# Layer 0's front and recurrence by halves of the tokens, with paired stack rows and new instruction orders

### Which function is being tuned?

```python
x = L0_attn_x
xn = _layernorm(x, axis=-1)
# layer 0's s
xp = xn @ Wx.T
Bm, Cm = xp[..., :N], xp[..., N:2 * N]          # N = 16
delta = jax.nn.softplus(xp[..., 2 * N:])
A = -jnp.exp(A_log)
def step(h, inp):
    dt, bt, ct, xt = inp
    dA = jnp.exp(dt[:, None, :] * A[None, :, None])
    h = dA * h + dt[:, None, :] * bt[:, :, None] * xt[:, None, :]
    y = jnp.einsum('bnh,bn->bh', h, ct) + D * xt
    return (h, y)
s = y @ Wout.T
# layer 0's ffn: attention block, then the experts
scores = jnp.einsum('bhqd,bhkd->bhqk', q, k) / hd ** 0.5
attn = jax.nn.softmax(jnp.where(causal, scores, -jnp.inf), axis=-1)
a = o @ Wo + bo + x
h2 = _ln(a, ln2_g, ln2_b)
mid = jax.nn.gelu(jnp.einsum('bsd,edf->bsef', h2, e_w1) + e_b1, approximate=False)
moe = jnp.einsum('bse,bsed->bsd', w, jnp.einsum('bsef,efd->bsed', mid, e_w2) + e_b2)
x = x + s * _silu(moe + a)
# layer 1
xn = _layernorm(x, axis=-1)
scores = jnp.einsum('bhnd,bhnod->bhno', q, K_all) * scale + pos_bias.T[None, :, None, :]
s = (softmax(scores) . V_all) * gate @ Wout.T + bout
g = _silu(_L1_ffn_ref(xn, router_w, expert_w1, expert_w2))
x = x + s * g
```

### Which lines change?

Layer 0's keys and queries are projected, split and written by halves of 256 tokens, and the statistics of the first norm are finished by halves. The stack has the same rows in another order: one transfer fills two parts' rows (128 KB), so a half has 6 transfers instead of 12, in both layers; the stack lies half by half. The scores of the second half's maxima read all 512 keys in every tile. The recurrence goes by halves of the tokens, two states in one step: eight steps for the first half, eight for the second, and the state at the first half's end is kept in `carry`; exponentials, scans and additions are then two instructions of 256 columns each, and the multiplications by B and C one of 2 x 256. Layer 0's result is formed for each half when its eight steps are done. All five orders are new; the matmuls for the bias rows (`bias:5`) stand behind the first scores, and ScalarE's order has 21 `table` steps instead of 17.

```diff
-Q_PARTS = ((0, 1, 3), (2, 4), (5,))
-K_PARTS = ((0, 2, 5), (1, 4), (3,))
+Q_PARTS = ((2, (0, 0)), (1, (0, 1)), (0, (1, 2)))
+K_PARTS = ((0, (0, 0)), (1, (1, 1)), (2, (0, 2)))
 ROWS = 8
-TOP_HIGH, TOP_LOW = 6, 7
+TOP_HIGH, TOP_LOW = ROWS // 2 - 1, ROWS - 1
...
     "SP": """
...
+        x:0 x:1 front:1 rows bias:0 rest part:0,0,1,0 part:0,0,1,1 part:0,1,1,0 stk:0,0,1,0 part:0,0,1,2 part:0,1,1,1
+        stk:0,0,1,1 stk:0,1,1,0 stk:0,0,1,2 stk:0,1,1,1 bcw bcl:0 bcl:1 bcl:2 bcl:3 part:0,1,1,2 stk:0,1,1,2
+        weights:0,0 weights:0,1 weights:0,2 weights:0,3 bcl:4 weights:0,4 weights:0,5 weights:0,6 bias:6 weights:0,7
+        bcl:5 bcl:6 bcl:7 bcl:8 bcl:9 bcl:10 bcl:11 bcl:12 bcl:13 bcl:14 bcl:15 bias:7,0 bias:7,1 bias:7,2 bias:7,3
+        weights:1,0 weights:1,1 weights:1,2 part:1,0,1,0 part:1,0,0,0 part:1,0,0,1 part:1,0,1,1 part:1,0,0,2
...
     "PE": """
-        bvec turnhh:0@4 turnhh:1@0 projv:0,0 kproj:0@0 qproj:0 turnx:0 bc@4 delta@2 projv:0,1 bias:5,0@4 bias:5,1@3
-        max:0,0@0 max:0,1@6 max:0,2@2 max:0,3@0 max:0,4@6 turn:0,0,0 max:0,5@2 max:0,6@0 turn:0,0,1 unit:0,0@6
...
+        bvec turnhh:0@4 turnhh:1@0 kproj:0@2 projv:0,0 qproj:0 kproj:1@0 turnx:0 qproj:1 bc@4 delta@0 projv:0,1
+        max:0,0@2 max:0,1@6 max:0,2@0 max:0,3@2 max:0,4@6 max:0,5@0 max:0,6@2 turn:0,0,0 max:0,7@6 turn:0,0,1
+        unit:0,0@0 unit:0,1@2 turn:0,0,2 unit:0,2@0 unit:0,3@6 pv:0,0@4 turn:0,0,3 unit:0,4@0 pv:0,1@2 unit:0,5@6
+        bias:5,0@4 out:0,0,0 unit:0,6@0 unit:0,7@2 max:0,8@6 out:0,0,1 max:0,9@0 pv:0,2@4 bias:5,1@2 max:0,10@6
+        pv:0,3@4 max:0,11@0 max:0,12@2 max:0,13@6 max:0,14@0 max:0,15@2 turn:0,1,0 max:0,16@6 out:0,0,2 unit:0,8@0
+        unit:0,9@2 out:0,0,3 unit:0,10@0 unit:0,11@6 pv:0,4@4 max:0,17@0 turn:0,1,1 max:0,18@2 max:0,19@6 pv:0,5
+        unit:0,12@0 max:0,20@2 flatT:0,0 unit:0,13@6 max:0,21@0 turn:0,1,2 unit:0,14@2 unit:0,15@6 pv:0,6@4 attout:0,0
...
     "ACT": """
-        front:0 table:1 pads:0 pads:1 rates turnhh:0 turnhh:1 norm qk:0 turnx:0 part:0,0,0,0 kmid:0 qmid:0 bc
-        part:0,0,0,1 stk:0,0,0,0,0 stk:0,0,0,0,1 part:0,0,0,2 stk:0,0,0,0,2 stk:0,1,0,0,0 stk:0,0,0,1,0 bias:1
-        stk:0,1,0,0,1 stk:0,0,0,1,1 stk:0,0,0,2,0 bias:3 delta stk:0,1,0,2,0 stk:0,1,0,1,0 stk:0,1,0,0,2 stk:0,1,0,1,1
-        dA:0 dA:1 dA:2 dA:3 turn:0,0,0 turn:0,0,1 unit:0,0 unit:0,1 dA:4 turn:0,0,2 unit:0,2 unit:0,3 unit:0,4 dA:5
...
+        front:0 table:1 pads:0 pads:1 rates turnhh:0 norm turnhh:1 qk:0,0 kmid:0,0 qk:0,1 part:0,0,0,0 qmid:0,0
+        kmid:0,1 part:0,0,0,1 turnx:0 part:0,0,0,2 stk:0,0,0,0 qmid:0,1 stk:0,0,0,1 part:0,1,0,0 stk:0,0,0,2 delta
+        part:0,1,0,1 stk:0,1,0,0 part:0,1,0,2 bc dA:0 dA:1 dA:2 bias:1 stk:0,1,0,1 stk:0,1,0,2 dA:3 turn:0,0,0
+        turn:0,0,1 unit:0,0 bias:3 unit:0,1 turn:0,0,2 unit:0,2 unit:0,3 osb:0,0,0 dA:4 unit:0,4 turn:0,0,3 unit:0,5
+        osb:0,0,1 dA:5 unit:0,6 unit:0,7 osb:0,0,2 osb:0,0,3 turn:0,1,0 unit:0,8 unit:0,9 unit:0,10 unit:0,11
+        turn:0,1,1 osb:0,1,0 unit:0,12 flatT:0,0 unit:0,13 turn:0,1,2 unit:0,14 unit:0,15 dA:6 unit:0,16 osb:0,1,1
+        unit:0,17 unit:0,18 unit:0,19 attnorm:0 turn:0,1,3 dA:7 osb:0,1,2 turnh:0 unit:0,20 unit:0,21 dA:8 unit:0,22
+        unit:0,23 dA:9 table:2 mm1:0,0,0 mm1:0,0,1 mm1:0,0,2 mm1:0,0,3 table:0 rexp:0,0 table:2 mm1:0,0,4 osb:0,1,3
+        mm1:0,0,5 mm1:0,0,6 mm1:0,0,7 mm1:0,0,8 mm1:0,0,9 mm1:0,0,10 table:0 dA:10 wT:0 table:2 mm1:0,0,11 mm1:0,0,12
+        mm1:0,0,13 mm1:0,0,14 mm1:0,0,15 mm1:0,0,16 mm1:0,0,17 mm1:0,0,18 mm1:0,0,19 mm1:0,0,20 mm1:0,0,21 mm1:0,0,22
+        mm1:0,0,23 table:0 dA:11 table:2 mm1:0,0,24 mm1:0,0,25 mm1:0,0,26 mm1:0,0,27 mm1:0,0,28 table:0 dA:12
+        flatT:0,1 dA:13 dA:14 dA:15 table:2 mm1:0,0,29 sout:0 attnorm:1 mm1:0,0,30 mm1:0,0,31 turnh:1 mm1:0,1,0
+        mm1:0,1,1 mm1:0,1,2 mm1:0,1,3 mm1:0,1,4 mm1:0,1,5 mm1:0,1,6 mm1:0,1,7 upd:0,0 mm1:0,1,8 mm1:0,1,9 table:0
+        rexp:0,1 table:2 mm1:0,1,10 mm1:0,1,11 mm1:0,1,12 mm1:0,1,13 mm1:0,1,14 mm1:0,1,15 mm1:0,1,16 mm1:0,1,17
+        mm1:0,1,18 mm1:0,1,19 mm1:0,1,20 wT:1 mm1:0,1,21 mm1:0,1,22 mm1:0,1,23 turnx:1,0 mm1:0,1,24 gate:0 qk:1,0
+        qmid:1,0 sout:1 kmid:1,0 mm1:0,1,25 mm1:0,1,26 table:0 rexp:1,0 table:2 mm1:1,0,0 mm1:0,1,27 mm1:0,1,28
+        mm1:0,1,29 mm1:0,1,30 mm1:1,0,1 mm1:1,0,2 mm1:0,1,31 mm1:1,0,3 mm1:1,0,4 table:0 exp1:0 exp1:1 exp1:2 tp:0
...
     "DVE": """
-        zeros bvec norm:0,0 norm:0,1 norm:1 hh:0 hh:1 norm:2 rates projv:0,0 qhead:0 kres:0 qk:0 bias:12 q2:0
-        projv:0,1 bias:2 bias:4 dt bias:5,0 bias:5,1 max:0,0 max:0,1 max:0,2 max:0,3 max:0,4 stB:0 max:0,5 scan:0
-        stB:1 max:0,6 scan:1 stB:2 stC:0 max:0,7 max:0,8 stC:1 max:0,9 max:0,10 scan:2 out:0,0,0 stB:3 max:0,11
...
+        zeros bvec norm:0,0 norm:0,1 norm:1,0 norm:1,1 hh:0 rates hh:1 norm:2 projv:0,0 kres:0,0 qhead:0,0 qk:0,0
+        kres:0,1 q2:0,0 qhead:0,1 qk:0,1 q2:0,1 bias:12 projv:0,1 dt max:0,0 max:0,1 max:0,2 max:0,3 max:0,4 max:0,5
+        max:0,6 bias:2 max:0,7 stB:0 stB:1 scan:0 bias:4 scan:1 stC:0 out:0,0,0 bias:5,0 max:0,8 max:0,9 bias:5,1
+        max:0,10 max:0,11 max:0,12 out:0,0,1 max:0,13 max:0,14 max:0,15 out:0,0,2 max:0,16 stB:2 stB:3 out:0,0,3 stC:1
+        max:0,17 max:0,18 max:0,19 max:0,20 scan:2 max:0,21 stC:2 attout:0,0 max:0,22 max:0,23 out:0,1,0 scan:3 stB:4
+        stB:5 scan:4 stC:3 scan:5 route:0,0 stC:4 stC:5 stB:6 out:0,1,1 stB:7 scan:6 scan:7 stC:6 out:0,1,2 wts:0,0
...
-        keys0, queries0 = (stack_words[:, b, :].bitcast(BF16).rearrange("p (t c) -> p t c", t=PAIRS) for b in range(2))
-        keys1 = stack_words[:, 0, :].bitcast(BF16).rearrange("p (t b c) -> p t b c", t=PAIRS, b=HALVES)
+        keys0 = stack_words[:, 0, :].bitcast(BF16).rearrange("p (b t c) -> p b t c", t=PAIRS, b=HALVES)
+        queries0 = stack_words[:, 1, :].bitcast(BF16).rearrange("p (b t c) -> p b t c", t=PAIRS, b=HALVES)
+        keys1 = stack_words[:, 0, :].bitcast(BF16).rearrange("p (b t c) -> p b t c", t=PAIRS, b=HALVES)
         queries1_words = stack_words[:, 1, 0:PAIRS * HALVES * P // 2]
-        queries1 = queries1_words.bitcast(BF16).rearrange("p (t c) -> p t c", t=PAIRS)
-        stack_k, stack_q = (keys0, keys1), (queries0, queries1)
+        queries1 = queries1_words.bitcast(BF16).rearrange("p (b t c) -> p b t c", t=PAIRS, b=HALVES)
...
+        PAIRS_OF_STATES = N // 2
+
+        def states(m):
+
+            return slice(2 * (m % PAIRS_OF_STATES), 2 * (m % PAIRS_OF_STATES) + 2)
+
+        def by_state(ap):
+
+            return ap.rearrange("p (n t) -> p n t", n=2)
...
         def part_out(engine, issue, l, a, qk, part):
 
             engine.wait_ge(((q_head, q_mid, q_last), (k_head, k_mid, k_last))[qk][part][l], a + 1)
             src = (qpart, kpart)[qk][part]
-            if l == 0:
-                issue(scr_parts0[qk, part].rearrange("h p c -> p h c"), src[:].rearrange("p (h c) -> p h c", h=HALVES))\
-                    .then_inc(part_written[qk][part], 16)
-                return
-            if a:
-                engine.wait_ge(part_written[qk][part], 32)
-            issue(part_scr(1, a, qk, part), src[:, (queries(1, a), half(a))[qk]]).then_inc(part_written[qk][part], 16)
-
-        def stack_in(engine, issue, l, a, qk, part, i):
+            if l or a:
+                engine.wait_ge(part_written[qk][part], 16 * (HALVES * l + a))
+            issue(part_scr(l, a, qk, part), src[:, half(a) if qk else queries(l, a)]).then_inc(part_written[qk][part], 16)
+
+        def stack_in(engine, issue, l, a, qk, i):
 
             if l == 0:
                 engine.wait_ge(*((zeroed, 1) if qk else (queries_zero, 1)))
@@ -538,14 +550,14 @@
                 engine.wait_ge(s2_ps[0], len(units[0]))
                 if not qk:
                     engine.wait_ge(queries_clear, 1)
-            engine.wait_ge(part_written[qk][part], 16 * (l * (a + 1) + 1))
-            row = (Q_PARTS, K_PARTS)[qk][part][i]
-            if l == 0:
-                dst = (queries0, keys0)[qk][:, :, half(a)]
-            else:
-                dst = keys1[:, :, 1 - a, :] if qk else queries1[:, :, tile(a)]
-            issue(dst[row:P:ROWS], part_scr(l, a, qk, part).rearrange("(r t) c -> r t c", t=PAIRS))\
-                .then_inc((stacked0, stacked1)[l][a], 16)
+            row, parts = (Q_PARTS, K_PARTS)[qk][i]
+            for part in sorted(set(parts)):
+                engine.wait_ge(part_written[qk][part], 16 * (HALVES * l + a + 1))
+            dst = keys1[:, 1 - a] if qk and l else (queries0, queries1, keys0)[l + 2 * qk][:, a]
+            first, second = (part_scr(l, a, qk, part).rearrange("(r t) c -> r (t c)", t=PAIRS) for part in parts)
+            both_parts = bass.AP(tensor=first.tensor, offset=first.offset,
+                                 ap=[first.ap[0], [second.offset - first.offset, 2], first.ap[1]])
+            issue(dst.rearrange("p t c -> p (t c)")[row:P:ROWS // 2], both_parts).then_inc((stacked0, stacked1)[l][a], 16)
 
...
-                def all_keys():
```

(84 more changed lines are left out.)

237 lines of the change are left out of this document (109 added, 128 removed).

### What does the profiler show before the change?

One profiled execution on the slowest core, in us unless ns is written; L12 is line 12 of the kernel. 1 busy time (PEld: TensorE's weight loads), 2 busy tenths in 40 slices (PEclk: granted clock), 3 DMA queues, 4 the chain that ended last, 5 costly groups with the idle time before them and its releaser, 6 DMA issues.

```text
span 204.2 us, 4526 instructions; the slowest of 8 cores (201.1 to 204.2 us)
## 1 busy us (share of the span) xinstructions
PE 177.0 (87%) x1548; PEld 132.9 (65%) x1548; DVE 153.4 (75%) x395; ACT 137.5 (67%) x250; POOL 63.3 (31%) x86
## 2 busy tenths in 40 slices
PE   1097039999889999999999999999999999999971
PEld 0053012444435467987888987999999898787851
DVE  4527189999989999832699999456848728999953
ACT  4055244585368998997889995612785999896930
POOL 8366800432007966224166534110302000000000
PEclk9999755999969999999999999999999999999996
DMA  5622759999940899996035241378732320000000
GB/s 113 189 69 77 190 147 239 313 260 279 266 161 3 124 166 329 230 352 245 5 104 196 112 142 64 105 148 194 234 84 67 80 67 0 0 5 0 3 16 13
DMA packets 21590, 27.53 MB, mean 135 GB/s; under 512 B 4864, under 2 KB 12936, under 8 KB 21568
## 3 DMA queue, kind: packets, MB, share of 16 engines
q1 hardware_dynamic: 18880, 25.92, 46.7%
q10 hardware_dynamic: 2688, 1.32, 2.5%
HBM read 25.62 MB, written 1.61 MB: 133 GB/s over the span
## 4 chain that ended last, share of the span: by engine, by line
PE 75%; DVE 11%; issue 3%; POOL 3%; ACT 3%; ACTq 2%; DMA 2%; DVEq 0%; POOLq 0%
PE ps L895 20%; PE ps L878 13%; PE ps L882 7%; PE ps L817 7%; PE ps L797 5%; PE ps L750 3%; PE ps L653 3%; DVE maxq L1425 3%; PE ps L785 2%; PE ps L647 2%; PE ps L757 2%; PE ps L740 2%; DMA front<-in_front 2%; ACTq L547 1%; PE ps L764 1%
## 5 line engine op out<-in xcount | busy, mean ns | idle before, releaser
L895 PE MATMUL ps<-w2s,mid 128*128 128x128 f32 x384 | 51.2, 278 | 0.1
L895 PEld LDWEIGHTS ps<-w2s,mid 128*128 128x128 f32 x384 | 47.2, 192 | 3.4 <-issue 2.0
L1251 POOL TENSOR_TENSOR ssm<-ssm 128x512 f32<-128x512 f32 x16 | 25.5, 1596 | 28.8 <-DVE ssm L1507 28.4
L878 PE MATMUL ps<-h2T,w1s 128*128 128x256 f32 x128 | 32.8, 387 | 0.0
L1079 ACT ACTIVATE mid<-ps,rest 128x256 f32<-128x256 f32 x64 | 26.3, 480 | 5.9 <-PE ps L895 3.0
L1425 DVE TENSOR_REDUCE maxq<-ps 128x2 f32<-128x256 f32 (+3 forms) x32 | 24.9, 818 | 1.5 <-PE ps L750 1.4
L1023 ACT ACTIVATE probs_all<-ps 128x768 f32<-128x768 f32 (+1 forms) x24 | 20.4, 880 | 6.5 <-PE ps L785 6.3
L878 PEld LDWEIGHTS ps<-h2T,w1s 128*128 128x128 f32 x128 | 21.7, 190 | 3.6 <-ACT mid L1079 0.5
L971 ACT ACT_TABLE_LOAD x17 | 21.8, 1283 | 1.6 <-PEq L1695 1.3
L1568 DVE SCALAR_TENSOR_TENSOR acc<-ps,wts,acc 128x128 f32<-128x128 f32 x46 | 14.5, 345 | 10.4 <-PE ps L895 8.8
L1501 DVE TENSOR_TENSOR_SCAN ssm<-ssm,bc_mem 128x512 f32<-128x512 f32 x16 | 19.8, 1248 | 0.1
(11 more groups left out here) (203 smaller groups left out, 258.9 us busy)
## 6 DMA issues: line engine op xcount, KB each, us to landing
bc_mem<-scr_bc SPq DMA_DIRECT2D x16, 512.0 KB, 9.4
w1s<-in_w SPq DMA_DIRECT2D x16, 256.0 KB, 7.6
w2s<-in_w SPq DMA_DIRECT2D x16, 256.0 KB, 8.5
bias_kT<-scr SPq DMA_DIRECT2D x4, 1024.0 KB, 16.7
stack_words<-scr_parts SPq DMA_DIRECT2D x24, 64.0 KB, 2.6
stack_words<-scr_parts ACTq DMA_DIRECT2D x12, 64.0 KB, 3.6
rest<-in_rest SPq DMA_DIRECT2D x1, 472.0 KB
scr_parts<-kpart SPq DMA_DIRECT2D x3, 128.0 KB, 2.0
```

The costliest lines, as they stand in the source:

```text
L878: ins = nc.tensor.matmul(ps[:, bank, 0:HW], w1s[:, e, tile(n % FT)], h2T[:, half(a)], start=True, stop=True)
L895: ins = nc.tensor.matmul(ps[:, out_bank(l, a, e), tile(i)], mid[:, m + P * i:m + P * (i + 1)], w2s[:, e, ft, :], start=(ft == 0 and i == 0 ...
L1251: nc.gpsimd.tensor_tensor(y, y, h_buf[:, m % SB, :], ALU.add).then_inc(y_added, 1)
```

### How fast was the old version?

| what | before |
|---|---|
| median of 3 runs | 207.9 us (206.23 to 229.16) |
| the profiled execution's own time | 205.99 us |
| its span on the slowest core | 204.2 us |
| spans of the 8 cores | 201.1 to 204.2 us |
| TensorE busy | 177.0 us (87%), 1548 matmuls |
| VectorE busy | 153.4 us (75%), 395 instructions |
| ScalarE busy | 137.5 us (67%), 250 instructions |
| GpSimd busy | 63.3 us (31%), 86 instructions |
| DMA | 27.53 MB in 21590 packets |

### Did it help?

New time over old: 1.0266, so slower.

| what | before | after |
|---|---|---|
| median of the kernel's runs | 207.36 us (4 runs) | 212.43 us (212.22 to 212.6, 4 runs) |
| ratio of the times | 1 | 1.0266, 95% interval 1.0197 to 1.0335 |
| spans of the 8 cores, profiled run | 201.1 to 204.2 us | 202.3 to 210.8 us |
| TensorE busy, slowest core | 177.0 us | 180.8 us |
| VectorE busy, slowest core | 153.4 us | 162.2 us |

What follows compares the result with a forecast made beforehand. The prediction took TensorE, full from 30 us and nearly so until the tail, as the bound. It summed 7 - 2 - 1 - 1.5 + 1 + 1 = 4.5 us, raised to 5.5 for order savings: 202.4 us, range 196.5 to 208.5.

Steps and rivals of the forecast that it cites:

- the first score starts earlier: Front of the kernel: half projections, fewer stack transfers and later bias rows put the first scores at about 24 us, not 31.
- a score that starts earlier moves everything behind it: From 30 us to the tail: TensorE is full or nearly full, so an earlier score start carries through; 7 us gain.
- The gain of 7 us: Front of the kernel: first scores at about 24 us instead of 31, entered in the sum as 7 us.
- what is given back: Score stretch: bias rows 1.2 to 2.4 us on TensorE, second-half scores about 1 us, bias steps added to VectorE, ScalarE's extra work.
- The number of stack transfers: Front: the change halves the number of stack transfers, part of the 7 us earlier first scores; no size of its own.
- ScalarE's cost: Score stretch: four more 1283 ns table loads and two short exponentials per long one; 1 to 2 us reaches TensorE, counted 1.5.
- The 1 us back from layer 1's tail: Layer 1's tail: the earlier first half of layer 0's result fills it a little, 1 us gained.
- The clock term: Half-clock stretch until after 35 us: a shorter gap may shorten it by at most 3 us, counted as 1.
- The other side: 30 to 120 us: ScalarE and VectorE become the limit, TensorE starves, 212.5 us; slower by over 2% given 0.11.

Runs made afterwards that it cites:

- the front alone: Kernel before, with keys and queries by halves, paired stack rows, bias rows behind first scores, key part early; recurrence and later order mostly old: ratio 1.0012, 207.34 us.

### Why was the prediction wrong?

The forecast was 202.4 us and faster; measured were 212.4 us, slower by 2.7%.

**Main cause.** The earlier start of the scores is worth nothing, because TensorE's idle time ahead of them was a wait for the bias table that VectorE makes (8.3 to 9.1 us on the eight cores), and VectorE's work did not become less. With the front alone changed and the recurrence left as it was, the first score came some 6 us earlier and the time was 1.0012 of that before (0.9985 to 1.004). The loss of 2.7% comes from what was added. One measured piece of it is a small transfer: the last part of the second half's keys (64 KB) was formed late, issued behind four transfers of 512 KB on SyncE's queue, and landed after 6.0 to 9.2 us. Formed earlier and issued ahead of them, it left a kernel 1.4% slower than before instead of 2.7%: that is 2.6 of the 5.5 us. With VectorE's last bias step moved ahead of the first scan and GpSimd's last two masks ahead of two pairs of additions as well, 0.6% is left. Another piece is the recurrence by halves, below.

The loss appears as a spread of the cores. Three of the eight were granted 0.50 from 45 to 50 us and ended at 210.4 to 210.8 us; the five others had 1.00 there and ended at 202.3 to 205.6 us, and the slowest of the eight is what is timed. Core 0, one of the three, idled 2.2 of 5 us just before. That such waits let the clock fall is argued and not shown, as another core idled 1.5 us there and kept 1.00.

**Right: the first score starts earlier.** The forecast had 24 us instead of 31; measured on the eight cores were 23.7 to 25.6 instead of 29.8 to 31.4 us. The projections are 0.88 and 0.85 us, for which 0.85 was put.

**Wrong: "a score that starts earlier moves everything behind it".** This is the step that failed. It took TensorE for the engine that sets the time from 30 us on, as it was busy there; but it was busy at half clock, beside a VectorE busy for 4.82 of 5 us. With the front alone changed the lead of 6 us was gone when the second kind of score began, at 37.2 to 39.2 us instead of 36.5 to 38.6. Up to there TensorE waited 1.7 to 2.1 us for VectorE's bias table and 0.5 to 2.1 us for its maxima, and its clock from 30 to 40 us was 0.52 instead of 0.67 (core 0). The first expert matmul came at 71.2 to 73.4 us, where it had been at 70.4 to 73.3. The gain of 7 us was thus one of 0. How the two reasons, VectorE's queue and the longer half clock, share in this was not separated.

**Mis-sized: what is given back.** The forecast saw that the bias steps and the maxima share VectorE, but charged VectorE nothing of its own. On the core that ended first it had 62.2 us of work before the first expert matmul instead of 56.3; with the front alone, 60.3 instead of 56.4 (core 0).

**Missed: the transfers.** The number of stack transfers was counted, not their place in the queue. That the second half needs its own last part, that GpSimd forms it late, and that it stood behind 2 MB, could be read from the new order. So could the bias step behind a scan that waits for transfers: with the small transfer put first, the slowest core idled 3.0 us at the matmul that needs this step.

**Missed: the recurrence has a cost of its own.** Alone, in the old orders, it made the kernel 1.65% slower (1.07 to 2.23%), 3.4 us. There it delays layer 0's result: GpSimd's additions are 28.6 us instead of 25.5, the last one starts 4.1 us later on one core. That accounts for some 1.7 us, the loss behind the first expert matmul on the two cores that kept full clock; two others were granted 0.81 from 124 to 130 us and lost 4 us, and why is not shown. In the new orders this part could not be told apart from the rest, and it is not a fixed cost: the kernel with 0.6% left has the same recurrence.

**Right in kind: ScalarE's cost.** The forecast had 1.5 us for table loads and exponentials. ScalarE has 21 loads instead of 17, 5.1 us more. Behind them TensorE waited 0.7 to 1.9 us for ScalarE's activations of the first expert half, where it had not waited before. The 1 us back from layer 1's tail was not found: the time from the first expert matmul to the end is the same, 131 us, although three score blocks fewer stand in it.

**The clock term.** A half-clock stretch shorter by 1 us was counted. The first one did end earlier (0.99 from 30 to 35 us, before 0.50), but another came at 45 to 50 us on the slow cores.

**The other side.** The way to 212.5 us was named, and a result slower by over 2% was given 0.11. The time was met, and half of the reason: VectorE was full (46.1 of 47 us from 24 to 71 us on the core that ended first) and TensorE waited for ScalarE. The transfer and the clock of single cores were not in it, so that the number agrees to 0.1 us is luck.

**What stays open.** With one scan for a pair and no carry, VectorE had 7 us less to do and the kernel was not faster (1.0219 against 1.0139 with two scans, intervals overlapping); so VectorE's total alone is not the limit, its order against GpSimd and ScalarE is part of it. How much the front and the recurrence cost together in the old orders was not run.

### What carries over to other kernels?

Before a gain in the front is put into a sum, ask which engine has to be done before the next stage starts, and count that engine's work up to there: a start 6 us earlier on TensorE was worth nothing while VectorE had 56 us of work in 70. See what an idle stretch waits for before it is called free: here it was VectorE's bias table. In an order with hand-placed transfers, look at what stands ahead of each small transfer that something waits for, and at every step behind one that waits for a transfer. With eight cores judged by the slowest, look at all of them: here the cores whose clock fell to 0.50 for 5 us among the scores ended 5 to 8 us behind the others.

### What did the runs show of the hardware?

One VectorE instruction of the changed kernel took 2.58 us, and the same form 0.45 us four microseconds later (core 3, timeline):

```profile
15.04 2.48 POOL L1293 TENSOR_TENSOR bias_kT<-bias_kT 68x1088 f32<-68x1088 f32 x1
```

```profile
15.22 2.58 DVE L1421 TENSOR_TENSOR qpart<-mid,qpart 128x256 bf16<-128x256 f32 x1
...
19.34 0.45 DVE L1421 TENSOR_TENSOR qpart<-mid,qpart 128x256 bf16<-128x256 f32 x1 [0.62 <-ACT qpart L1016]
```

The long one lies across a GpSimd instruction of two inputs and ends 0.3 us behind it. The Trainium skill, SBUF — State Buffer, section "SBUF: two separate sides", describes VectorE and GpSimd as sharing one pair of ports, held as an exclusive lock for a whole instruction by whichever starts first, when VectorE reads two inputs from SBUF and GpSimd reads SBUF too; the trace agrees. On seven of the eight cores the longer of these two subtractions took 2.28 to 2.58 us. In the kernel before the same subtraction, of 512 columns, took 0.68 us; there GpSimd's instruction beside it took 1.83 us, where two of half its size take 0.67 us each.

Splitting a scan costs more than its halves: 16 scans of 512 columns took 19.8 us in the kernel before, 32 of 256 took 24.4 us, and the carries 2.2 us more (one line of the page before, three of the page after). The shortest of each kind, 1.19 us for 512 columns, 0.66 us for 256 and 0.72 us for 256 with the start value read from `carry`, show the cost without the longer ones beside GpSimd.

```profile
L1501 DVE TENSOR_TENSOR_SCAN ssm<-ssm,bc_mem 128x512 f32<-128x512 f32 x16 | 19.8, 1248 | 0.1
```

```profile
L1530 DVE TENSOR_TENSOR_SCAN ssm<-ssm,carry,bc_mem 128x256 f32<-128x256 f32 x16 | 12.5, 829 | 0.0
...
L1530 DVE TENSOR_TENSOR_SCAN ssm<-ssm,bc_mem 128x256 f32<-128x256 f32 x16 | 11.9, 789 | 0.0
...
L1538 DVE COPY carry<-ssm 128x2 f32<-128x2 f32 x8 | 2.2, 272 | 0.1
```
